# Two PSUM banks that carry B and C of a state scan in turn, products on GpSimd, half-height scores, and an epilogue in pairs

**Profile.** The page is one execution under the profiler, slowest core; times in us unless marked ns, Lnnn a source line. Parts: engine busy times, 40 slices in busy tenths (PEclk is TensorE's granted clock), DMA queues, the critical chain, the costliest instruction groups (busy, mean ns, idle before and its releaser), DMA issues.

```text
span 862.2 us, 12957 instructions
## 1 busy us (share of the span) xinstructions
PE 698.8 (81%) x4626; PEld 480.7 (56%) x4626; DVE 616.2 (71%) x1130; ACT 386.6 (45%) x648; POOL 338.6 (39%) x396
## 2 busy tenths in 40 slices
PE   2866699787799996799699996789699978859964
PEld 1655469676355773477255773467256745725532
DVE  4477664865687778975787778975784598369983
ACT  3256463355746432426646432426644243175520
POOL 5033131231267755532367755431324132125431
PEclk9988699889799996999699996999799899989995
DMA  6033320100000000000000000000000000000000
GB/s 192 19 118 108 123 73 13 74 14 1 1 13 1 13 1 13 0 14 2 19 13 1 13 2 0 1 2 1 19 1 1 1 0 1 2 19 1 1 1 18
DMA packets 8877, 19.59 MB, mean 23 GB/s; under 512 B 1992, under 2 KB 4712, under 8 KB 8048
## 3 DMA queue, kind: packets, MB, share of 16 engines
q1 hardware_dynamic: 7088, 15.63, 5.2%
q10 hardware_dynamic: 1728, 3.15, 1.3%
HBM read 17.20 MB, written 1.57 MB: 22 GB/s over the span
## 4 chain that ended last, share of the span: by engine, by line
PE 47%; DVE 29%; issue 9%; ACT 8%; POOL 5%; DMA 1%; DVEq 0%; POOLq 0%; SPq 0%; ACTq 0%
DVE scan_arena L1596 6%; PE ps L842 5%; PE ps L846 4%; PE ps L845 4%; PE ps L844 4%; PE ps L843 4%; PE ps L1144 4%; PE ps L1097 3%; POOL scan_arena L543 3%; PE ps L1073 2%; PE ps L1061 2%; PE ps L922 2%; DVE scan_arena L1587 2%; DVE t_mx L1403 2%; PE ps L1088 2%
## 5 line engine op out<-in xcount | busy, mean ns | idle before, releaser
L543 POOL TENSOR_TENSOR scan_arena<-scan_arena,s_x 128x512 f32<-128x512 f32 x96 | 123.4, 1286 | 161.1 <-ACT scan_arena L777 161.1
L842 PE MATMUL ps<-x_h,sw_h 128*128 128x512 f16 x192 | 78.3, 408 | 65.3 <-DVE scan_arena L1603 26.9
L768 ACT ACTIVATE scan_arena<-s_dt,a_all 128x512 f32<-128x512 f32 x96 | 68.5, 717 | 83.6 <-DVE scan_arena L1596 83.4
L1596 DVE TENSOR_TENSOR_SCAN scan_arena<-scan_arena 128x512 f32<-128x512 f32 x48 | 81.3, 1694 | 1.6
L536 POOL TENSOR_TENSOR scan_arena<-scan_arena 128x512 f32<-128x512 f32 x44 | 73.4, 1668 | 16.3 <-DVE scan_arena L1603 16.2
L845 PE MATMUL ps<-x_d,sw_d 128*128 128x512 f16 x192 | 78.3, 408 | 0.0
L846 PE MATMUL ps<-x_e,sw_d 128*128 128x512 f16 x192 | 78.2, 408 | 0.0
L844 PE MATMUL ps<-x_h,sw_l 128*128 128x512 f16 x192 | 78.2, 407 | 0.0
L843 PE MATMUL ps<-x_l,sw_h 128*128 128x512 f16 x192 | 78.1, 407 | 0.0
L842 PEld LDWEIGHTS ps<-x_h,sw_h 128*128 128x128 f16 x192 | 20.4, 106 | 94.1 <-DVE scan_arena L1587 34.5
L1603 DVE SCALAR_TENSOR_TENSOR scan_arena<-ps,scan_arena 128x512 f32<-128x512 f32 x96 | 66.0, 687 | 4.7 <-PE ps L846 2.4
(11 more groups left out here) (298 smaller groups left out, 1843.7 us busy)
## 6 DMA issues: line engine op xcount, KB each, us to landing
scan_arena<-in_w_scan_dram SPq DMA_DIRECT2D x5, 1280.0 KB
x_raw<-in_x_t_dram ACTq DMA_DIRECT2D x12, 256.0 KB, 2.7
scan_arena<-in_w_exp_dram SPq DMA_DIRECT2D x3, 768.0 KB
w<-in_w_dram SPq DMA_DIRECT2D x1, 1728.0 KB
out_dram<-scan_arena SPq DMA_DIRECT2D x4, 384.0 KB, 2.6
scan_arena<-in_w_att_dram SPq DMA_DIRECT2D x1, 1152.0 KB
scan_arena<-in_w_att_dram SPq DMA_DIRECT2D x1, 576.0 KB
s_dt<-in_x_t_dram SPq DMA_DIRECT2D x2, 256.0 KB, 5.9
```

Of the source, the lines that this page charges most:

```text
L543: tt(s_w[:, i % NW, :], s_w[:, i % NW, :], s_x[:, i // N1, :], ALU.mult).then_inc(s_wxs.sem, 1)
L768: act(s_a[:, i % NA_, :], s_dt[:, i // N1, :], ACT.Exp, scale=a_all[:, i:i + 1]).then_inc(s_as.sem, 1)
L842: mm(o, a[0], b[0], start=True, stop=False)
L1596: e.tensor_tensor_scan(s_h[:, i % NH, :], s_a[:, i % NA_, :], scan_in(g, i), 0.0, ALU.mult, ALU.add).then_inc(s_hs.sem, 1)
```

**Timings so far.**

- time, median of 3 runs: 865.62 us (864.21 to 865.88)
- the profiled execution's own time: 863.93 us
- its span: 862.2 us

**Task.**

```python
def _L0_tok_ref(x, Wqkv, bqkv, Wproj, bproj):      # 12 heads of 16, queries max-pooled in pairs
    ...
    attn = softmax(einsum('bhwqd,bhwkd->bhwqk', q * scale, k), axis=-1)
    ...
def _L1_attn_ref(x, A, W_delta, delta_bias, W_B, W_C):      # 192 channels, 16 states each
    delta = softplus(x @ W_delta.T + delta_bias)
    B_sel = (x @ W_B.T).reshape(B, Lx, Dx, Nx)
    C_sel = (x @ W_C.T).reshape(B, Lx, Dx, Nx)
    dA = delta[..., None] * A
    A_bar = exp(dA)
    Bx = (A_bar - 1.0) / dA * delta[..., None] * B_sel * x[..., None]
    # along time: h = a_t * h + bx_t ; y_t = sum(h * c_t, axis=-1)
    ...
def _L1_ffn_ref(x, W1, b1, W2, b2, Wo, bo, gamma, beta):
    h = relu(einsum('bsd,id->bsi', x, W1) + b1)
    pred = einsum('bsi,di->bsd', h, W2) + b2
    out = einsum('bsd,ed->bse', pred, Wo) + bo
    return (out - mean(out)) * rsqrt(var(out) + 1e-5) * gamma + beta
h = _L0_tok_ref(x, ...)
h = h + _L0_attn_ref(layernorm(h), ...)
h = h + _L0_ffn_ref(layernorm(h), ...)
h = h + _L1_attn_ref(layernorm(h), ...)
h = h + _L1_ffn_ref(layernorm(h), ...)
```

**Patch.** In groups 0 and 1 a tile now has one PSUM bank, 6 for even and 7 for odd tiles. B lands in it, VectorE forms the scan's input in place there and scans from it, then C lands in the same bank, ScalarE copies C to SBUF (`s_ce`), and GpSimd multiplies the scanned state by it; VectorE no longer multiplies. B of tile i+2 waits for ScalarE's copy of C of tile i, and C of a tile waits for its scan. `s_w` keeps two buffers there, the third holds one of the two C copies. In all groups the masked queries have 4 heads' width in place of 8, and the scores of chunks 0 and 1 are matmuls over 64 rows, alternating between the upper and the lower 64 rows and between banks 1 and 2. The epilogue of all groups works on pairs of blocks: GpSimd's epsilon addition moves to VectorE, the mean is subtracted before the reciprocal root is known, ScalarE scales two of the four blocks, transposes, first layer, copies and stores go by halves, and the last norm takes four fused operations with gamma and four with the residual.

```diff
-        t_qm, t_qmr = sb("t_qm", [P, W, 8, NQ]), sb("t_qmr", [P, W, 4, NQ])
+        t_qm, t_qmr = sb("t_qm", [P, W, 4, NQ]), sb("t_qmr", [P, W, 4, NQ])
...
+        s_c = [s_w[:, 2, :], sb("s_c", [P, GT])[:, :]]
...
-        CHUNKS = [[(0, j) for j in range(4)], [(1, j) for j in range(4)], [(0, 4), (0, 5), (1, 4), (1, 5)]]
...
+        CHUNKS = [[(w, 2 * c + j) for w in range(W) for j in range(2)] for c in range(3)]
...
-        def input_in_psum(g):
-            return g >= G - 2
+        def taking_turns(g):
+            return g < G - 2
+        def nw(g):
+            return 2 if taking_turns(g) else NW
         def scan_bank(g, i, c):
-            return ((0, 1) if g >= G - 2 and i % 2 else (6, 7))[c]
+            if taking_turns(g):
+                return 6 + i % 2
+            return ((0, 1) if i % 2 else (6, 7))[c]
+        def tail_bank(g, j, c):
+            return ((0, 1) if j and g >= G - 2 else (6, 7))[c]
...
+                tt(t_qm[:, :, :, :], t_qx[:, :, :].unsqueeze(2).to_broadcast([P, W, 4, NQ]),
+                   halfmask[:, :].unsqueeze(1).unsqueeze(3).to_broadcast([P, W, 4, NQ]), ALU.mult).then_inc(t_qmask.sem, 1)
                 wait(e, t_qmax, g, 2 * b + 2)
                 tt(t_qmr[0:CR, :, :, :], t_qxr[:, :, :].unsqueeze(2).to_broadcast([CR, W, 4, NQ]),
-                   headmask[0:CR, 0:4].unsqueeze(1).unsqueeze(3).to_broadcast([CR, W, 4, NQ]), ALU.mult).then_inc(t_qmask.sem, 1)
+                   halfmask[0:CR, :].unsqueeze(1).unsqueeze(3).to_broadcast([CR, W, 4, NQ]), ALU.mult).then_inc(t_qmask.sem, 1)
             def rstd(g, k):
...
+            def weighted_product(g, k):
+                wait(e, s_ce, g, k + 1)
+                wait(e, s_hs, g, k + 1)
+                tt(s_h[:, k % NH, :], s_h[:, k % NH, :], s_c[k % 2], ALU.mult).then_inc(s_pr.sem, 1)
             def weigh(g, i):
...
+                tt(s_w[:, i % nw(g), :], s_w[:, i % nw(g), :], s_x[:, i // N1, :], ALU.mult).then_inc(s_wxs.sem, 1)
...
                 if slot == 0:
                     weigh(g, 0)
-                    weigh(g, 1)
+                    if not taking_turns(g):
+                        weigh(g, 1)
+                elif i < NT and taking_turns(g):
+                    if not second:
+                        weighted_product(g, i - 1)
+                    elif i + 1 < NT:
+                        weigh(g, i + 1)
+                    if second and i:
+                        add_product(g, i - 1)
                 elif i < NT and not second:
                     if i + 1 < NT:
                         weigh(g, i + 1)
-                    add_product(g, i - 1)
-                elif tail == 0:
+                elif tail == 0 and taking_turns(g):
+                    weighted_product(g, NT - 1)
                     add_product(g, NT - 1)
                 elif tail in (1, 6):
                     k = int(tail == 6)
-                    wait(e, kn_aggr, g, GB * (k + 1))
-                    e.tensor_scalar(kn_ve[:, :], kn_mv[:, :, 1], EPS, None, ALU.add).then_inc(kn_eps.sem, 1)
                     wait(e, kn_eps, g, k + 1)
                     tt(kn_rs[:, :], kn_ve[:, :], minus_half[:, :], ALU.pow).then_inc(kn_rstd.sem, 1)
                 elif tail == 4:
-                    wait(e, kn_norm, g, GB)
+                    wait(e, kn_n0, g, 2)
                     tt(h[:, g % 3, :, :], h[:, g % 3, :, :], bcast(R_FBETA), ALU.add).then_inc(f_be.sem, 1)
...
                     again(e, f_dn, g, 2)
                 act(s_a[:, i % NA_, :], s_dt[:, i // N1, :], ACT.Exp, scale=a_all[:, i:i + 1]).then_inc(s_as.sem, 1)
+            def keep_c(g, i):
+                wait(e, s_cps, g, i + 1)
+                if i >= 2:
+                    wait(e, s_pr, g, i - 1)
+                else:
+                    again(e, s_pr, g, NT)
+                act(s_c[i % 2], bank(scan_bank(g, i, 1)), ACT.Copy, scale=1 / WS).then_inc(s_ce.sem, 1)
             def scan_less(g, i):
                 wait(e, s_as, g, i + 1)
-                if i >= NW:
-                    wait(e, s_bx if input_in_psum(g) else s_hs, g, i - NW + 1)
+                if i >= nw(g):
+                    wait(e, s_bx, g, i - nw(g) + 1)
                 else:
-                    again(e, f_g, g, 1)
-                act(s_w[:, i % NW, :], s_a[:, i % NA_, :], ACT.Copy, bias=-1.0).then_inc(s_ws.sem, 1)
+                    again(e, kT, g, 2)
+                act(s_w[:, i % nw(g), :], s_a[:, i % NA_, :], ACT.Copy, bias=-1.0).then_inc(s_ws.sem, 1)
             def scan_step(g, slot):
...
+                if i < NT and second and taking_turns(g):
+                    if i + 1 < NT:
+                        scan_less(g, i + 1)
+                    keep_c(g, i)
+                elif i + 1 < NT and not second:
+                    if not taking_turns(g):
+                        scan_less(g, i + 1)
                     if i + 2 < NT:
                         scan_exp(g, i + 2)
+                elif tail == 2:
+                    wait(e, kn_ctr, g, GB)
+                    wait(e, kn_rstd, g, 1)
+                    for b in (2, 3):
+                        act(k_xn[:, b, :], k_xn[:, b, :], ACT.Copy, scale=kn_rs[:, b:b + 1]).then_inc(kn_n1.sem, 1)
                 elif tail == 3:
-                    wait(e, kT, g, 1)
-                    act(k_xa[:, :], bank(6), ACT.Copy).then_inc(kTa.sem, 1)
+                    for j in range(2):
+                        wait(e, kT, g, j + 1)
+                        act(k_xa[:, 2 * T * j:2 * T * (j + 1)], bank(tail_bank(g, j, 0), P, 0, 2 * T), ACT.Copy).then_inc(kTa.sem, 1)
                 elif tail == 4:
-                    wait(e, f_up, g, 1)
-                    act(f_h[:, :], bank(6), ACT.Relu, bias=fb1_c[:, 0:1]).then_inc(f_rl.sem, 1)
+                    for j in range(2):
+                        wait(e, f_up, g, j + 1)
+                        act(f_h[:, 2 * T * j:2 * T * (j + 1)], bank(6 + j, P, 0, 2 * T), ACT.Relu,
+                            bias=fb1_c[:, 0:1]).then_inc(f_rl.sem, 1)
             def scan(g):
                 for slot in range(S_SEGS):
...
-                wait(e, t_qmask, g, 2 * b + 2)
-                wait(e, t_er, g, 2 * b + 2)
-                if g == 0 and b == 0 and c == 2:
-                    e.wait_ge(c_pad, 3)
-                if c == 2:
-                    wait(e, t_sub, g, 3 * b + 1)
-                elif b and c == 0:
-                    wait(e, t_ptl, g, 3 * b - 1)
-                elif b:
+            def scores_in_halves(g, b):
+                wait(e, t_qmask, g, 2 * b + 1)
+                wait(e, t_ea, g, 2 * b + 2)
+                if b:
                     wait(e, t_ptl, g, 3 * b)
                 else:
                     again(e, t_ptl, g, 3 * GB)
-                for k, (w, j) in enumerate(CHUNKS[c]):
-                    o = bank(S_BANK[c], P, P * k, P * k + P)
-                    if j < 4:
-                        last = mm(o, t_qm[:, w, 2 * j:2 * j + 2, :], t_ka[:, w, :], start=True, stop=True)
-                    else:
-                        last = mm(o, t_qmr[:, w, 2 * j - 8:2 * j - 6, :], t_kr[:, w, :], start=True, stop=True)
+                for k in range(4):
+                    for c in range(2):
+                        w, j = CHUNKS[c][k]
+                        r = slice(64 * c, 64 * c + 64)
+                        last = mm(bank(S_BANK[c], P, P * k, P * k + P), t_qm[r, w, 2 * (j % 2):2 * (j % 2) + 2, :], t_ka[r, w, :],
+                                  start=True, stop=True)
+                        if k == 3:
+                            last.then_inc(t_s.sem, 1)
+            def scores_of_rest(g, b):
+                wait(e, t_qmask, g, 2 * b + 2)
+                wait(e, t_er, g, 2 * b + 2)
+                if g == 0 and b == 0:
+                    e.wait_ge(c_pad, 3)
+                wait(e, t_sub, g, 3 * b + 1)
+                for k, (w, j) in enumerate(CHUNKS[2]):
+                    last = mm(bank(S_BANK[2], P, P * k, P * k + P), t_qmr[:, w, 2 * j - 8:2 * j - 6, :], t_kr[:, w, :], start=True,
+                              stop=True)
                 last.then_inc(t_s.sem, 1)
...
                 return split_mm(o, (sw_h[:, n, :], sw_l[:, n, :], sw_d[:, n, :], sw_d[:, n, :]), group_x(q, 0, GT))
             def scan_b(g, i):
-                ahead = 2 if g >= G - 2 else 1
-                if i >= ahead:
-                    wait(e, s_hs if input_in_psum(g) else s_bx, g, i - ahead + 1)
-                elif i:
+                if i >= 2 and taking_turns(g):
+                    wait(e, s_ce, g, i - 1)
+                elif i >= 2:
+                    wait(e, s_hs, g, i - 1)
+                elif i and not taking_turns(g):
                     wait(e, t_h, G - 1, GB)
                     again(e, s_hs, g, NT)
                 elif i == 0:
                     again(e, f_b, g, 2)
-                    again(e, f_rl, g, 1)
+                    again(e, f_rl, g, 2)
                     if g == 0:
                         e.wait_ge(c_bcs, 5)
```

(76 more changed lines are left out.)

**Effect.** The kernel now needs 3.4% more time.

The change made the kernel slower: 895.68 us median (890.22 to 896.36) against 865.75 us (864.21 to 866.33), a ratio of 1.034 with a 95% interval from 1.030 to 1.039. The profiled execution has a span of 894.3 us.

What follows compares the result with a forecast made beforehand. The prediction took TensorE to bound stages 2 and 3, busy 165 of 194 us each. Gains of 24 us (waits), 8 us (scores, mask) and 4 us (epilogue) sum to 36 us; some 8 us given back leaves 838 us, between 820 and 862.

Steps and rivals of the forecast that it cites:

- VectorE sheds 28 us per stage: Stages 2 and 3: product off VectorE (16.4 us) and faster scan from PSUM (11.4 us) lower its busy time to about 123 us.
- Half of TensorE's 24.1 us of waiting per stage comes back, 24 us over two stages: Stages 2 and 3: of TensorE's idle time ahead of the scan's matmuls (13.5 us product, 10.4 us input), 12 us per stage go.
- B waits about 0.8 us for the copy, mostly covered: Scan: B of tile i+1 waits for the copy after C of tile i-1, about 0.8 us, mostly covered by other threads' matmuls.
- GpSimd and ScalarE have room: Stages 2 and 3: GpSimd rises from 98 to about 130 us, ScalarE from 90 to about 105 us, both below TensorE.
- Half-height scores overlap: Attention scores: overlapping halves halve 8.9 us per stage; with the shorter mask, 2 us in each of four stages, 8 us.
- Four us from the last epilogue: Last epilogue: two operations after the norm (0.97 and 0.96 us) go and halves overlap, gaining 4 us.
- The strongest way to a slower time: Scan: queued copies of C and products stall TensorE 0.5 us more in each of 48 tiles, about 890 us; slower had chance 0.08.
- 8 us given back to a lower clock under denser work and to longer GpSimd operations: Whole kernel: a lower granted clock under denser work and longer GpSimd operations take back some 8 us of the gain.

**Why the prediction was wrong.**

The change was forecast to bring 865.6 down to 838 us, between 820 and 862; the kernel took 895.7, 29.9 us more than the kernel before beside it. The main cause: with B and C of a tile in one bank, C may be written only when the tile is scanned, and that scan stood late in VectorE's order, behind steps of the attention and middle threads that themselves waited, mostly for TensorE. TensorE waited 36.4 us for the scan in one of the two three-thread stages, where all its waits ahead of the scan's matmuls had been 24.1 us. Over its 24 tiles, 88 us passed between the moment when a tile's B and its multiplication by x were done and the start of VectorE's work on it. With nothing changed but VectorE's input and scan placed half a step earlier, these 88 us fell to 7 us and the kernel took 859.1 us: against the kernel before on the same chip it gained 4.4 us, so the order was worth some 34 us.

- **VectorE sheds 28 us per stage: right.** Its busy time fell from 151 to 124 us. The scan from PSUM took 1220 ns.
- **Half of TensorE's 24.1 us of waiting per stage comes back, 24 us over two stages: the step that failed.** Where 12 us of waiting were to go, TensorE's idle time ahead of the scan's matmuls grew from 24.1 to 38.6 us in the second of the two stages. The forecast took the old waits for a matter of load, with VectorE "nearly full", and counted only the new wait for ScalarE's copy. But before, VectorE was busy for 151 of 194 us and idle for the other 43. With B and C in banks of their own and the product kept on GpSimd, VectorE was busy for 143 us, and TensorE's waits in the second stage stayed at 23.6 us: the lighter load alone bought nothing there. The forecast also left out the other new wait in the diff, C of a tile for that tile's scan. Before, that scan could lag behind C, as only VectorE's product needed both. The two stages grew by 17 and 20 us, some 4 us of each as longer busy time of TensorE, at a lower granted clock, the rest as its idle time. With the scan of before put back and the rest of the change kept, the kernel took 857.8 us, so all of the loss lies in the scan. The banks in turn with the product left on VectorE took 887.7 us: 30 us of some 36 come from the banks in that order.
- **B waits about 0.8 us for the copy, mostly covered: right.** Its waits were 2.1 us in a stage.
- **GpSimd and ScalarE have room: right on load, incomplete on order.** GpSimd rose to 117 and 113 us, under the 130 forecast, and ScalarE to 103 us, of over 210. But their queues had their own order: with the scan early, VectorE's input waited 37.9 us per stage for the multiplication by x behind it; with that also half a step earlier the wait was 14.2 us and the kernel took 839.9 us. That is the forecast's size of gain, from a change with an order that the forecast took for granted: the two stages were 184 and 183 us, some 10 us less each than before, and 23 us were gained against the kernel before on that chip.
- **Half-height scores overlap: right in kind.** The sixteen matmuls of a batch took 1.09 us on the chain against 1.88. Little of it reached the end: stages 0 and 1 were 2 us shorter, where 4 had been counted, and with the scan of before put back stages 2 and 3 took 192.6 us each, about 1 us less than before, where 2 had been counted.
- **Four us from the last epilogue: right.** It took 22.2 us against 26.9.
- **The strongest way to a slower time came near by luck: 890 us, from the wrong wait.** It named the copy of C behind ScalarE's other work. The traces give the copy 2.1 us and the scan 36.4 us.
- **8 us given back to a lower clock under denser work and to longer GpSimd operations: a term that no run shows.** The granted clock in the two stages was 0.88 and 0.90 against 0.91 and 0.93 before, but with more idle time; in the kernel of 839.9 us, whose work was denser, it was 0.93. GpSimd's additions became shorter, 1266 ns against 1667.

The Trainium skill, in "PSUM — Partial Sum Buffer", section "Engine vs sequencer instructions", says that the queues of ScalarE, VectorE and GpSimd are strictly first in, first out. The trace agrees: in the changed kernel B of one tile lay ready from 560.3 to 570.1 us and its multiplication by x from 561.8 us on, while VectorE stood idle for 4.45 us of that time ahead of a reduction that came earlier in its order.

What stays open: putting B and C back in banks of their own, with GpSimd's product kept, took 870.4 us, more than the 857.8 us with the product on VectorE. Slower operations (scan 1897 against 1658 ns), later weighting and one buffer less for the scan's input are all there and were not told apart. Nor was it tried how much of the change's loss would go if TensorE's order alone were altered.

**What to carry to other kernels.**

When two results come to share a buffer, write down for each writer the wait that this adds, and then look where the instruction that releases it stands in its engine's fixed order and what stands ahead of it. An idle time of the bottleneck engine is not bought back by taking load off the engine it waits for, if that engine itself stands in front of an instruction that is not ready. Try the order before judging the buffer: here the same banks and the same operations gave 895.7 or 839.9 us.

**What the runs showed of the hardware.**

A scan on VectorE took 1220 ns in every run where one operand came from PSUM. With all operands in SBUF, in stages 2 and 3, its mean was 1694 ns before and 1897 ns with more GpSimd work beside it, though single ones took 1.23 us. GpSimd's addition on 128 x 512 fell from 1667 to 1266 ns when the scan no longer read two operands from SBUF. The Trainium skill, in "SBUF — State Buffer", section "SBUF: two separate sides", tells of a pair of ports that VectorE and GpSimd take in turn as an exclusive lock, when VectorE has two inputs in SBUF and GpSimd reads SBUF too; these numbers agree with it, and so does the longest single scan of before, 3.59 us. With the scan in SBUF and the product on GpSimd, GpSimd's addition took 1327 ns, so it was not slowed by as much there as before.

Matmuls over 64 rows, alternating between the upper and the lower half and between two banks, overlapped: sixteen took 1.09 us on the chain where those over 128 rows took 1.88 us, while one still lasts about as long (median 272 against 275 ns, with modelled ends). Whether the halves or the two banks made the difference was not tried.
